# Layer 2's experts in the stage of layers 0 to 2, with their sums on GpSimd and one squaring step for both blocks of units

**Trace summary.** The page is one execution under the profiler, slowest core; times in us unless marked ns, Lnnn a source line. Parts: engine busy times, 40 slices in busy tenths (PEclk is TensorE's granted clock), DMA queues, the critical chain, the costliest instruction groups (busy, mean ns, idle before and its releaser), DMA issues.

```text
span 3215.7 us, 39978 instructions
## 1 busy us (share of the span) xinstructions
PE 2390.4 (74%) x13590; PEld 1307.3 (41%) x13729; DVE 2548.0 (79%) x5554; ACT 1665.8 (52%) x3215; POOL 560.1 (17%) x610
## 2 busy tenths in 40 slices
PE   3688686867858858667767311899689898898988
PEld 1334233333334333333332110333266676676763
DVE  3396798898998999989989765778578787777874
ACT  1335444436236254443452322566578887788872
POOL 0000300300301103003021020000333233232320
PEclk9788797878977969878878555899799999999999
DMA  2001010101001100000011003210488878888751
GB/s 68 1 15 46 10 42 31 28 22 38 25 22 43 31 28 24 22 31 22 25 34 36 10 24 91 66 33 1 154 245 240 225 227 231 220 233 224 231 165 43
DMA packets 270757, 265.92 MB, mean 83 GB/s; under 512 B 15224, under 2 KB 244234, under 8 KB 268986
## 3 DMA queue, kind: packets, MB, share of 16 engines
q1 hardware_dynamic: 270554, 263.37, 28.7%
HBM read 130.48 MB, written 124.45 MB: 79 GB/s over the span
## 4 chain that ended last, share of the span: by engine, by line
PE 42%; DVE 33%; ACT 11%; issue 8%; DMA 2%; POOL 2%; SPq 1%; DVEq 0%; POOLq 0%; ACTq 0%
PE banks L2642 6%; PE banks L2688 3%; PE banks L2602 2%; ACT t L2629 2%; PE banks L422 2%; DVE t L955 2%; DVE t L1020 2%; PE banks L1085 2%; PE banks L1089 2%; ACT t L2553 2%; DVE t L952 1%; DVE t L1017 1%; DVE t L1169 1%; PE banks L2215 1%; PE banks L2544 1%
## 5 line engine op out<-in xcount | busy, mean ns | idle before, releaser
L2618 DVE CUSTOM_DVE_ANT_0 t<-banks,t 128x640 f32<-128x640 f32 (+7 forms) x512 | 379.8, 752 | 96.1 <-PE banks L2642 33.3
L2629 ACT ACTIVATE t<-t 128x640 f32<-128x640 f32 (+7 forms) x512 | 390.3, 780 | 55.0 <-DVE t L2618 53.5
L2642 PE MATMUL banks<-ident,t 128*128 128x128 f32 x2304 | 363.5, 283 | 43.1 <-ACT t L2629 23.6
L2642 PEld LDWEIGHTS banks<-ident,t 128*128 128x128 f32 x2304 | 253.2, 142 | 118.2 <-ACT t L2629 52.4
L1119 ACT ACTIVATE t<-banks 128x512 f32<-128x512 f32 x128 | 76.5, 598 | 299.1 <-PE banks L1085 298.7
L548 POOL TENSOR_TENSOR t<-t 128x512 f32<-128x512 f32 x28 | 48.1, 1717 | 983.7 <-ACT t L520 983.7
L2583 POOL TENSOR_TENSOR t<-t 128x512 f32<-128x512 f32 x96 | 122.7, 1278 | 530.8 <-DMA t<-relative_scratch 496.4
L1740 ACT ACTIVATE t<-t 128x16 f32<-128x16 f32 x256 | 82.8, 324 | 253.8 <-DVE t L1704 201.2
L2673 DVE COPY t<-banks 128x512 f32<-128x512 f32 x256 | 176.2, 688 | 36.4 <-PE banks L2642 32.6
L2602 PE MATMUL banks<-t 128*128 128x512 bf16 (+3 forms) x640 | 173.5, 323 | 16.0 <-DVE t L2618 8.9
L1085 PE MATMUL banks<-t 128*128 128x512 f32 x256 | 144.6, 648 | 32.6 <-DVE t L1165 31.7
(11 more groups left out here) (453 smaller groups left out, 5996.8 us busy)
## 6 DMA issues: line engine op xcount, KB each, us to landing
relative_scratch<-t SPq DMA_DIRECT2D x128, 512.0 KB, 3.5
t<-relative_scratch SPq DMA_DIRECT2D x128, 512.0 KB, 5.1
relative_scratch<-t SPq DMA_DIRECT2D x128, 256.0 KB, 4.1
t<-in_wmoe SPq DMA_DIRECT2D x64, 384.0 KB, 3.1
t<-cut_scratch SPq DMA_DIRECT2D x192, 64.0 KB
t<-t SPq DMA_DIRECT2D x16, 512.0 KB, 4.6
cut_scratch<-t SPq DMA_DIRECT2D x8, 768.0 KB, 4.1
z_scratch<-t SPq DMA_DIRECT2D x8, 512.0 KB, 3.3
```

The source lines that it names most:

```text
L2618: nc.vector.tensor_tensor_reduce(s.s[z][:, 0:n], ps[:, b0:b0 + 1 + i // 4, :].rearrange("p b n -> p (b n)")[:, 0:n], s.bias[r][:, j, WIDE ...
L2629: nc.scalar.activation(s.s[z][:, 0:n], s.s[z][:, 0:n], ACT.Exp, scale=-1.0, bias=s.least[:, z:z + 1]).then_inc(*a.mark("weights", u))
L2642: nc.tensor.transpose(ps[:, 4 + c % 2, (t - lo) * P:(t - lo + 1) * P], s.s[u % NS][:, t * P:(t + 1) * P], k.ident[:]).then_inc(*e.mark("tu ...
```

**Timings so far.**

| | before |
|---|---|
| time, median of 3 runs | 3222.31 us (3211.36 to 3226.47) |
| the profiled execution's own time, its span | 3217.52 us, 3215.7 us |
| busy: TensorE, VectorE, ScalarE, GpSimd | 2390.4, 2548.0, 1665.8, 560.1 us |
| chain that ended last: TensorE, VectorE, ScalarE, issue | 42%, 33%, 11%, 8% |
| mean granted TensorE clock | 0.852 of full speed |

**Reference program.**

```python
# L2_attn: projections, a convolution, gates, then a recurrence over all tokens (a scan), then
retrieved = einsum(Y, Q) * sel_C_gate
y = retrieved @ readout_w
y = group_norm(y over time and channels of a group) * gn_w + gn_b
y = y * silu(z) + D_param * x_conv
out = residual + y @ out_w
# L2_ffn: 8 experts, the best 2 of each token, 176 hidden units, and a shared expert
scores = sigmoid(xf @ gate_w.T); sel = top_k(scores + expert_bias, 2)
h = square(relu(bf16((xf * score) @ w_up[e])))     # bf16
routed = bf16(h @ w_down[e])                       # summed over the two chosen experts
shared = square(relu(xf @ shared_w_up.T)) @ shared_w_down.T
# as the kernel joins them, xn being the norm of x:
x = x + silu(ffn(xn)) * attn(xn)
```

**Patch.**

- The experts of layer 2 (`moe2_*`) run in the first stage, as two more coroutines per engine (letters `n` and `o`), unit by unit as the first stage cuts the tokens. They use memory that earlier parts leave when they end (the mixer's, the heads', layer 1's experts', and other buffers), and PSUM banks 0 to 2 and E0 to E0 + 2.
- The second stage is gone. The readout (`p`), the loads (`l`) and the last products (`z`, `ends2_dve`) are steps of the first stage too; the last unit's retrieved values no longer go through memory.
- GpSimd adds the experts' products (`moe2_pool`), where VectorE did.
- Both blocks of hidden units are squared in one VectorE operation on all 128 partitions.
- The recurrence's two large buffers `kc` and `qc` lie in `xT`, and all orders of the first stage are new strings.

```diff
-def moe2_dve(k, s, half, b):
+def moe2_dve(k, s, u):
     ...
     for x in range(E2):
         if x + 1 < E2:
             yield
             scaled(x + 1)
-        for j in range(2):
-            yield
-            dve.wait_ge(a, "hid", b, x, j)
-            tt(o.hid[0:F2S[j], j], o.hid[0:F2S[j], j], o.hid[0:F2S[j], j], ALU.mult).then_inc(*v.mark("squared", b, x, j))
-        yield
-        dve.wait_ge(a, "rounded", b, x)
-        dve.wait_ge(v)
-        tt(o.acc[:], o.acc[:], o.rounded[:], ALU.add).then_inc(*v.mark("acc", b, x))
-    yield
-    dve.wait_ge(a, "gate", b)
-    tt(o.gate[:], o.gate[:], o.s_T[:], ALU.mult).then_inc(*v.mark())
-    yield
-    dve.wait_ge(v)
-    dve.wait_ge(k.queue("x1_back"), "all")
-    tt(xt, xt, o.gate[:], ALU.add).then_inc(*v.mark("x", b))
+        yield
+        dve.wait_ge(a, "hid", u, x, 1)
+        tt(o.hid, o.hid, o.hid, ALU.mult).then_inc(*v.mark("squared", u, x, 1))
+
+def moe2_pool(k, s, u):
+    half = u % 2
+    nc, pool, o = k.nc, k.pool, s.half[half]
+    e, a, v, g = moe2_lines(k, half)
+    for x in range(E2):
+        yield
+        if x == 0:
+            pool.wait_ge(v, "acc", u)
+        pool.wait_ge(a, "rounded", u, x)
+        pool.wait_ge(g)
+        nc.gpsimd.tensor_tensor(o.acc, o.acc, o.rounded, ALU.add).then_inc(*g.mark("acc", u, x))
     ...
+def ends2_dve(k, s, u):
+    nc, dve, v, g = k.nc, k.dve, k.line("ends2_dve"), by_batch(s.gate[u])
+    tt, xt = nc.vector.tensor_tensor, of_unit(k.xT[:], u)
+    yield
+    dve.wait_ge(k.line(f"moe2{u % 2}_act"), "gate", u)
+    dve.wait_ge(k.line("out2_dve"), "summed", B - 1, 1)
+    tt(g, g, of_unit(s.s_T, u), ALU.mult).then_inc(*v.mark())
+    yield
+    dve.wait_ge(v)
+    dve.wait_ge(k.queue("x1_back"), "all")
+    tt(xt, xt, g, ALU.add).then_inc(*v.mark("x", u))
     ...
 def moe2_banks(half):
-    return 2 + 3 * half, 3 + 3 * half, 4 + 3 * half
+    return (0, 1, 2) if half == 0 else (E0, E0 + 1, E0 + 2)
     ...
-def side_by_side_pool(k, s):
-    in_turn(TURNS_POOL, {"mixer": every(lambda u: mixer_pool(k, s, u)), "turns": every(lambda u: turns_pool(k, s, u))})
+def side_by_side_pool(k, s, o):
+    in_turn(TURNS_POOL, {"mixer": every(lambda u: mixer_pool(k, s, u)), "turns": every(lambda u: turns_pool(k, s, u)),
+        "half0": units2(lambda u: moe2_pool(k, o, u), 0), "half1": units2(lambda u: moe2_pool(k, o, u), 1)})
     ...
-        s.kc, s.qc, s.g = sb([P, CH, DH2]), sb([P, CH, DH2]), [sb([P, 6, CH]) for _ in range(2)]
+        s.kc, s.qc = (k.xT[:, j * CH * DH2:(j + 1) * CH * DH2].rearrange("p (t d) -> p t d", d=DH2) for j in range(2))
     ...
 def layers(k):
     ...
+    k.xT = nc.alloc_sbuf_tensor("xT", [P, B * T], F32)
     layers012(k, keep)
-    k.xT = nc.alloc_sbuf_tensor("xT", [P, B * T], F32)
-    with ExitStack() as held:
-        outputs2(k, held, keep)
```

More of the change, by code:

```diff
@@ L41 @@
 ATT1, WORK, MOE1 = 6784, 5464, 5 * TB + 140
+MIXER, HEADS, EXPERTS, STRAND = 12496, 7168, 5772, 4224
 class Line:
@@ L1796, in back_act @@
     act.wait_ge(e, "out", u)
-    nc.scalar.copy(s.ret_f, ps[0:2 * NH, S0].rearrange("p (b t) -> p b t", b=B)).then_inc(*a.mark("out", u))
+    if u == UNITS0 - 1:
+        act.wait_ge(k.line("in2_dve"), "kq", u)
+        act.wait_ge(k.line("turn2_act"), u, 1, 3)
+    out = o.ret[:, :, u * P:(u + 1) * P] if u == UNITS0 - 1 else s.ret_f
+    nc.scalar.copy(out, ps[0:2 * NH, S0].rearrange("p (b t) -> p b t", b=B)).then_inc(*a.mark("out", u))
 def back_sp(k, s, keep):
-    for u in range(UNITS0):
+    for u in range(UNITS0 - 1):
         yield
@@ L1816 @@
[L1816 to L1820, removed]
@@ L1871 @@
+    "ononoononnoononn"
 )
 TURNS_SP = (
-    "xbwxwwqixqwwwwwwiqxwwititxwxwwqwwwtiixiqwwwwttwwqwwwbiwxxixitwwwwwwwqitiwixxttwwwwbwwwiwixxitwbtwwwwqwiwixiwbtww"
-    "wwwwtiixbtwwiwwwwwtwiitxbitbb"
+    "bwtixlqxwwqxxqqwwwwwwwwxxiiitqtwwwwwwwwxxiiittqwwwwwwwwbxxiiittqwwwwwwwwbxxiiittqwwwwwwwwbxxiiittwwwwwwwwbxiiitt"
+    "wwwwwwwwbxiiillllttwwbwwwwxliiilttlbllllll"
 )
 LETTERS = {"m": "mixer", "a": "att1", "f": "ffn0", "e": "moe1", "i": "in2", "t": "turn2", "g": "gates2", "k": "gates_out",
-           "r": "rec", "b": "back", "c": "turns", "w": "experts", "q": "turn0", "x": "x"}
+           "r": "rec", "b": "back", "c": "turns", "w": "experts", "q": "turn0", "x": "x", "n": "half0", "o": "half1", "p": "readout",
+           "z": "ends", "l": "loads"}
@@ L1927, in every, with units2, side_by_side_pe @@
     return straight(*(part(u) for u in range(UNITS0)))
-def side_by_side_pe(k, s):
+def units2(part, half):
+    return straight(*(part(u) for u in range(half, UNITS0, 2)))
+def side_by_side_pe(k, s, o):
     free = banks_free(k)
@@ L2008, in layers012 @@
         s.at = s.coef[:].rearrange("p n a j -> p n (a j)")
-        s.rows, s.kd = sb([P, NBL, BS, DH2 + 1]), sb([P, NBL, BS, DH2])
+        strand = sb([P, STRAND])
+        take = carved(strand)
+        s.rows = take((NBL, BS * (DH2 + 1))).rearrange("p n (l d) -> p n l d", l=BS)
+        s.kd = take((NBL, BS * DH2)).rearrange("p n (l d) -> p n l d", l=BS)
+        o = outputs2_views(s, mixer, heads, experts, work, strand)
         early = carved(work)
@@ L2020, in layers012 @@
         k.meet()
-        side_by_side_pe(k, s)
-        side_by_side_act(k, s)
-        side_by_side_dve(k, s)
-        side_by_side_pool(k, s)
-        side_by_side_sp(k, s, keep)
+        side_by_side_pe(k, s, o)
+        side_by_side_act(k, s, o)
+        side_by_side_dve(k, s, o)
+        side_by_side_pool(k, s, o)
+        side_by_side_sp(k, s, o, keep)
         k.meet()
@@ L2057, in chunks, with outputs2_views, half @@
     return x.rearrange("p (c t) -> p c t", t=P)
+LAST = UNITS0 - 1
+def outputs2_views(s, mixer, heads, experts, work, strand):
+    o = Bag()
+    def half(take):
+        h = Bag()
+        h.rb = w = Bag()
+        w.rank, w.score, w.comb, w.top = take((NT, E2)), take((NT, E2)), take((NT, E2)), take((NT,))
+        w.beats, w.more, w.lower = take((NT, E2 * E2)), take((NT, E2 * E2)), take((E2, E2))
+        w.beats, w.more = (x.rearrange("p t (e f) -> p t e f", e=E2) for x in (w.beats, w.more))
+        h.lg, h.combT, h.hs, h.acc = take((NT, E2)), take((TB,)), take((2, TB)), take((TB,))
+        h.xs = [take((TB // 2,)).bitcast(BF16) for _ in range(2)]
+        h.hid, h.rounded = take((TB,)).bitcast(BF16).rearrange("p (j t) -> p j t", j=2), take((TB // 2,)).bitcast(BF16)
+        return h
+    first, second, third, fourth = carved(mixer), carved(heads), carved(experts), carved(work)
+    early = first((E2 * F2 + 2 * E2 * D,))
+    o.f_up = early[:, 0:E2 * F2].rearrange("p (e n) -> p e n", e=E2)
+    o.f_down = early[:, E2 * F2:].rearrange("p (j e n) -> p j e n", j=2, e=E2)
+    o.up = first((E2 * F2 // 2,)).bitcast(BF16).rearrange("p (e n) -> p e n", e=E2)
+    o.down = first((E2 * D,)).bitcast(BF16).rearrange("p (j e n) -> p j e n", j=2, e=E2)
+    o.out_w, o.sup, o.sdown = first((2, D)), first((F2,)), first((2, D))
+    o.wr, o.ebias, o.pick, o.f_pick = first((E2,)), first((E2,)), first((E2,)), first((E2,))
+    o.read_w, o.group, o.gn_w, o.gn_b, o.dp = first((DI2,))[0:2 * NH], first((P,)), first((2,)), first((2,)), first((2,))
+    o.sums, o.stat, o.ab = first((2, 2)), first((2, 2)), first((2, 2))
+    o.half = [half(first), half(second)]
+    o.gate = [early[:, n * TB:(n + 1) * TB] for n in range(6)] + [first((TB,)) for _ in range(2)]
+    o.xn = [None] * UNITS0
+    o.xn[0], o.xn[2], o.xn[1], o.xn[3] = first((TB,)), first((TB,)), second((TB,)), second((TB,))
+    o.y = second((2, T))
+    o.zx, o.sq = third((4, T)).rearrange("p (w j) t -> p w j t", w=2), third((TB,))
+    o.xn[4], o.xn[6] = third((TB,)), third((TB,))
+    o.ret, o.xn[5], o.xn[7] = fourth((B, T))[0:2 * NH], fourth((TB,)), fourth((TB,))
+    o.s_T = carved(strand)((B * T,))
+    return o
@@ L2060, in outputs2_sp, with of_batch, of_unit, chunks @@
+def of_batch(x, b):
+    return x.rearrange("p (c b t) -> p b c t", b=B, t=P)[:, b]
+def of_unit(x, u):
+    return x.rearrange("p (b c t) -> p c b t", b=B, t=P)[:, u]
+def chunks(x):
+    return x.rearrange("p (c t) -> p c t", t=P)
+def by_batch(x):
+    return x.rearrange("p (b t) -> p b t", b=B)
 def outputs2_sp(k, s, keep):
     sp, d, loads = k.nc.sync, k.dram, k.queue("o2_loads")
-    for out, name in ((s.read_w, "readw2"), (s.group, "c_group"), (s.gn_w, "gnw2"), (s.gn_b, "gnb2"), (s.dp, "dp2"),
-                      (s.wr, "wr2"), (s.sup, "sup2")):
-        sp.dma_start(out[:], d[name]).then_inc(*loads.mark())
@@ L2065, in outputs2_sp @@
-    for h in range(2):
-        sp.dma_start(s.half[h].rb.lower, d["c_lower"]).then_inc(*loads.mark())
-    sp.dma_start(s.ret[:], keep.ret).then_inc(*loads.mark())
-    sp.dma_start(s.out_w[:], d["outw2"].rearrange("(k p) n -> p k n", p=P)).then_inc(*loads.mark())
-    sp.dma_start(s.ebias[:], d["eb2"].unsqueeze(0).partition_broadcast(P)).then_inc(*loads.mark())
-    sp.dma_start(s.sdown[0:F2S[0], 0], d["sdown2"][0:P, :]).then_inc(*loads.mark())
```

(193 more changed lines are left out.)

348 lines of the change are left out of this document (159 added, 189 removed).

**Forecast.** VectorE's work from 1740 to 2261 us, 333 us at 95%, bounded the saving at 171 us; recurrence end 2032 plus 110 gave 2142 against 2261, 119. Taking 140 between them, it predicted 3080 us, 3005 to 3165.

**Effect.** New time over old: 0.9724, so faster.

| | before | after |
|---|---|---|
| time, median of 4 runs each | 3217.18 us | 3126.82 us (3121.73 to 3141.44) |
| ratio, 95% interval | | 0.9724 [0.9681, 0.9767] |
| profiled execution, its span | 3217.52, 3215.7 us | 3127.64, 3125.5 us |
| busy: TensorE, VectorE, ScalarE, GpSimd | 2390.4, 2548.0, 1665.8, 560.1 us | 2409.1, 2527.5, 1624.4, 652.4 us |
| last step of the recurrence, last addition of layer 2 (starts) | 1962.2, 2260.4 us | 2039.6, 2167.9 us |

The account below looks back on a forecast made before the run.

Parts of the forecast that it names:

- The barrier and the second stage would go: Between the two stages, 1740 to 2261 us: the 25 us of store, barrier and loads are removed.
- The recurrence would end 65 us later: Last block's recurrence: ends some 65 us later, at 2032 us, as its links wait behind experts' operations.
- the bound of 171 us: 1740 to 2261 us: VectorE's 333 us of work at 95% needs about 350 us in place of 521.
- Taking 43.6 us of sums from VectorE: Layer 2's experts: GpSimd takes the 64 additions, 43.6 us, off VectorE's work in 1740 to 2261 us.
- The squares merged, counted as no gain: Experts' squares on VectorE: 64 on 128 partitions and 64 on 48 become 64 of double length, no gain.
- 100 to 110 us behind the recurrence: After the recurrence: a fifth of the experts' work and four readouts take 100 to 110 us in all.
- the 25 estimated: Four readouts after the recurrence: 25 us each, from their products, ScalarE passes and VectorE passes.
- a fifth had been estimated: By the letters of the orders, about a fifth of the experts' work is left behind the recurrence.
- The new orders as a mere risk: Whole first stage: new orders could cost its 1740 us ten per cent, 174 us, ending near 3250; slower 0.08.
- Taking 140 between 119 and 171: Total saving: 140 us, chosen between 119 (end at 2142 against 2261 us) and the bound of 171.

**Why the change is faster, and by less than forecast.**

The forecast was 3080 us, a gain of about 140 us, by moving the experts into the gaps of the recurrence's last part. Its direction held; the gain was 90 us (3217.18 to 3126.82, ratio 0.9724 [0.9681, 0.9767]).

**The main cause.** The experts of layer 2 now run beside the recurrence's last two units instead of in a stage behind it. The smaller part of the gain comes from the new orders of the first stage: on the kernel before, those alone gave 3185.86 against 3215.23 us (ratio 0.9897 [0.987, 0.9923]), about 30 of the 90 us. The other 60 are what the move gives in all. With all else of the change kept and only the experts, the readout and the last products put behind the recurrence again, the kernel took 3250.85 us, 124 us more than the change; that is more than 60 because 353 us then follow the recurrence, in a worse order than the old second stage with its 298.

The traces give the same account. The orders bring the recurrence's end 31 us forward (1962.2 to 1930.8 us); the experts push it back by 109 (1930.8 with the orders alone, 2039.6 with the change); what follows the recurrence shrinks from 298 to 128 us, which gives 170, among it the 25 us of store, barrier and loads between the old stages. 31 - 109 + 170 = 92, the shift of layer 2's end from 2260.4 to 2167.9 us.

**The barrier and the second stage would go: right.** The 269 us stage and the 25 us in front of it are no longer there. What the 25 us alone were worth, no run shows.

**The recurrence would end 65 us later: near in number, by luck, and the step whose mechanism failed.** It ended 77 us later. But the 65 us held no term for the new orders, which alone bring that end 31 us forward; the experts pushed it back by 109 us, not by 65. Two misses nearly cancelled each other. What failed is the supposition behind the bound of 171 us, that VectorE would be filled to 95% and so take the experts' work into its gaps. VectorE was busy 90% of the seventh unit's stretch and 74% of the last unit's. With the experts left out, VectorE was idle 67 of the 307 us up to the recurrence's end; with them it was idle 73 of 416. The 103 us of added busy time came with 109 us of added time. The order of each engine is fixed, and the recurrence's steps stand one by one between experts' steps. VectorE's line in the trace after, where it is full (start, us, line; L2479 scales an expert's input, L2512 squares, the L16xx lines are the recurrence):

```profile
1981.93 0.68 DVE L2479 TENSOR_TENSOR t<-t,banks 128x512 bf16<-128x512 f32 x1
1982.53 0.68 DVE L1676 TENSOR_TENSOR t<-xT 128x512 f32<-128x512 f32 x1
1983.13 0.68 DVE L2512 TENSOR_TENSOR t<-t 128x1024 bf16<-128x1024 bf16 x1
1983.73 0.67 DVE L1679 TENSOR_REDUCE t<-t 128x32 f32<-128x512 f32 x1
1984.33 0.67 DVE L2479 TENSOR_TENSOR t<-t,banks 128x512 bf16<-128x512 f32 x1
1984.92 0.20 DVE L1682 TENSOR_TENSOR t<-t 128x32 f32<-128x32 f32 x1
1985.04 0.68 DVE L2512 TENSOR_TENSOR t<-t 128x1024 bf16<-128x1024 bf16 x1
1985.65 1.64 DVE L1685 TENSOR_TENSOR t<-t 128x512 f32<-128x512 f32 x1
```

In these lines each step of the recurrence stands behind an expert's operation, and elsewhere that operation itself waits: VectorE stood idle 25.6 us in front of the scaling, for TensorE's product. Leaving out the squares, 38 us of VectorE's busy time, brought the recurrence's end forward by 12 us only (2039.6 to 2027.3), while those waits grew to 34.0 us. This fits a path through both engines, in which less work on one is partly taken up by waits for the other; that it is one path was not shown. Which links hold it stays open: the attempt to shorten TensorE's part, its score products in bf16, came with a lower granted clock (0.66 instead of 0.74 in the recurrence's last unit), which took most of the relief. It more than halved VectorE's waits for that product up to the recurrence's end (18.9 to 7.8 us), brought that end forward by only 4 us, and left the time at 3138.25 us.

**Taking 43.6 us of sums from VectorE: right in the count, wrong in the effect.** With the sums back on VectorE the kernel took 3133.62 us, no measurable difference, and VectorE was busy 2538.6 us instead of 2527.5. The sum of the forecast took the 43.6 us off a busy time in which overlaps count once; by starts and durations in the trace before, the sums' share of that was some 39 us. The 64 sums put back took 44 us of durations on VectorE, but all of its instructions between 1626 and 2169 us took only 22 us more (457 to 479): the other half had come back as longer instructions while GpSimd worked. The recurrence's 128x64 multiplication took 316 ns in the mean with GpSimd's sums beside it and 256 without, at most 1.04 against 0.26 us, and single ones of the readout's last passes 2.15 us instead of 1.28. The Trainium skill, "SBUF — State Buffer", section "Who interferes with whom", says that the port pair which VectorE and GpSimd share is an exclusive lock, and that a VectorE instruction with two inputs in SBUF contends with a GpSimd instruction that reads SBUF. The trace agrees: the two-input multiplications grew, GpSimd's own sums took up to 3.08 us, 1.15 in the median, while VectorE's scaling, with one input in PSUM, stayed at or below 0.69 us.

**The squares merged, counted as no gain: sound as far as is known.** Their durations add up to 45.6 us instead of 53.0. What the merge gave in time, no run shows; leaving the squares out altogether gave 5 us (3121.82).

**100 to 110 us behind the recurrence: a little short.** It was 128 us. Even with the experts left out it was 117: the readouts followed one another at 24 us each there (27 in the change), close to the 25 estimated, and the eight pairs of last operations, another 11 us, come after them. The experts left behind the recurrence, a quarter of them by the sums (16 of 64) where a fifth had been estimated, add 11 us net; without them the readout's own products on TensorE ran at a granted clock of 0.57 instead of 0.81.

**The new orders as a mere risk: wrong in sign.** They were priced only as the way in which the change could turn out slower, and what acts was placed between 1740 and 2261 us. The stretch from 1740 us, taken for the last block's recurrence, also holds 112 us of the seventh unit's, which ended at 1852. The orders gave about 30 us, nearly all of it before 1630 us, which made up for most of the delay that was underestimated.

**Taking 140 between 119 and 171: the wrong way to lean.** The sum by letters and rows gave 119, the bound by VectorE's work 171; layer 2's end moved by 92. Of the 48 us between 140 and 92, this choice makes 21, the stretch behind the recurrence 17 (127 instead of 110 us), the recurrence's end 10 (2042 instead of 2032 us). The bound needed an engine that can be filled, and here none was: in the stretch from the sixth unit's recurrence to the end of layer 2, VectorE worked 420 of 543 us and TensorE 369.

**What to carry to other kernels.**

Before work is moved into another engine's gaps, ask what stands in line behind it: in a fixed order each step of a serial chain waits for the moved step ahead of it and for what that one waits for, and here the gaps did not fill: the chain grew by about the work moved into it. The move still pays when what leaves the other place is longer: here 109 us went into the chain and 170 came out behind it. When orders are rewritten along with a move, time them alone on the old kernel: here they were a third of the gain.

**What the runs showed of the hardware.**

- Sums on GpSimd are not free for VectorE. 64 additions of 128x512 on GpSimd (80.8 us there) lengthened VectorE's instructions by 22 us in sum, half of the 44 us that they cost on VectorE, and the kernel's time was the same within the noise either way (3126.82 and 3133.62 us). The Trainium skill, "Perfetto Trace Analysis", section "Optimizing Scalar/DVE Operations", warns that moving operations between these two might not help; this case's trace agrees.
- Less work on TensorE came with a lower clock. With the score products' work cut from two f32 matmuls of about 0.6 us to one in bf16, the granted clock fell from 0.82, 0.74 and 0.81 to 0.76, 0.66 and 0.62 in the three stretches, and an untouched bf16 matmul (48 columns of weights, 512 of data) went from 425 to 526 ns in the mean. Of about 50 us to be saved on TensorE, at most 18 were. All four executions show it over the whole span (0.846 to 0.849, with the change 0.863 to 0.868), and on the same chip the kernel without the squares had 0.865 to 0.870. Why the clock fell is not shown.
